# LSTM steps with a recurrent input: high passes of three gates, not two, ahead of the first low pass

### What is the reference?

```python
def step(carry, x_t):                       # one LSTM step, hidden size 128
    h, c = carry
    g = x_t @ Wih.T + h @ Whh.T + bias
    i, f, gg, o = jnp.split(g, 4, axis=-1)
    c = sigmoid(f) * c + sigmoid(i) * tanh(gg)
    h = sigmoid(o) * tanh(c)
    return (h, c), None
...
h = relu(einsum('ts,bsh->bth', adj, x @ Wg0 + bg0))
h = relu(einsum('ts,bsh->bth', adj, h @ Wg1 + bg1))
for p in range(1, 5):                       # windows of p rows; the last row gets the LSTM's result
    nw = T // p
    wins = h[:, :nw * p, :].reshape(B * nw, p, H)
    last = lstm_last(Wih[p-1], Whh[p-1], bih[p-1], bhh[p-1], wins)
    h = h.at[:, arange(nw) * p + (p - 1), :].set(last.reshape(B, nw, H))
```

### What does the change do?

A step with j > 0 now issues the high passes of gates I, G and F, then waits for the low half, then the low passes of I, G and F; gate O follows as before. Ahead of it were the high passes of I and G alone. The number of matmuls and the steps with j = 0 stay as they were.

```diff
-                    for m, z in gates[:2]:
+                    ahead = 2 if j == 0 else 3
+                    for m, z in gates[:ahead]:
                         if apart[k] and gates_before[k] + m >= 4:
                             pe.wait_ge(sa(g, "a_gate"), i * TG + gates_before[k] + m - 3)
                         term(g, k, m, z, src, *v, j == 0, True, 0)
...
-                    for m, z in gates[:2]:
+                    for m, z in gates[:ahead]:
                         term(g, k, m, z, src, *v, j == 0, True, 1).then_inc(sa(g, "a_gatep"), 1)
-                    for m, z in gates[2:]:
+                    for m, z in gates[ahead:]:
                         if apart[k]:
                             pe.wait_ge(sa(g, "a_gate"), i * TG + gates_before[k] + m - 3)
                         term(g, k, m, z, src, *v, j == 0, True, 0)
```

### What did one profiled run look like?

One profiled execution on the slowest core, in us unless ns is written; L12 is line 12 of the kernel. 1 busy time (PEld: TensorE's weight loads), 2 busy tenths in 40 slices (PEclk: granted clock), 3 DMA queues, 4 the chain that ended last, 5 costly groups with the idle time before them and its releaser, 6 DMA issues. The chain is left out here.

```text
span 1387.3 us, 27428 instructions
## 1 busy us (share of the span) xinstructions
PE 1268.5 (91%) x8454; PEld 1123.1 (81%) x8454; DVE 1020.0 (74%) x2911; ACT 802.8 (58%) x1756; POOL 436.9 (31%) x546
## 2 busy tenths in 40 slices
PE   2899999999999999999997999979999899997998
PEld 2778787787877878778786877869998799985998
DVE  6677877778777787777875999967775688856675
ACT  3575775756757577575775777722221677752332
POOL 3121312213112131121311222268885333312332
PEclk7899999999999999999999999999999899987999
DMA  9200000000000000000000000000000000000222
GB/s 273 69 1 1 1 1 0 0 0 0 0 0 0 0 0 0 0 0 1 0 1 0 1 0 0 1 1 0 0 0 1 0 0 0 0 1 23 76 68 76
DMA packets 24696, 20.72 MB, mean 15 GB/s; under 512 B 1744, under 2 KB 20304, under 8 KB 24400
## 3 DMA queue, kind: packets, MB, share of 16 engines
q1 hardware_dynamic: 24656, 20.21, 5.1%
HBM read 11.82 MB, written 8.39 MB: 15 GB/s over the span
## 5 line engine op out<-in xcount | busy, mean ns | idle before, releaser
L579 ACT ACTIVATE gate<-ps,b_lstm 128x256 f32<-128x256 f32 (+2 forms) x624 | 300.8, 558 | 42.3 <-PE ps L606 42.0
L604 PE MATMUL ps<-H_hi,w_hi 128*128 128x256 f32 (+2 forms) x624 | 212.5, 342 | 30.0 <-ACT gate L579 18.2
L605 PE MATMUL ps<-H_hi,w_lo 128*128 128x256 f32 (+2 forms) x624 | 205.2, 330 | 0.0
L606 PE MATMUL ps<-H_lo,w_hi 128*128 128x256 f32 (+2 forms) x624 | 195.0, 333 | 6.7 <-DVE H_lo L548 6.5
L477 POOL TENSOR_TENSOR hid_lo<-hid,hid_hi 128x256 fp32r<-128x256 f32 (+2 forms) x96 | 88.1, 917 | 345.5 <-DVE hid L545 345.5
L604 PEld LDWEIGHTS ps<-H_hi,w_hi 128*128 128x128 f32 x624 | 117.5, 188 | 56.1 <-ACT gate L579 25.5
L589 ACT ACTIVATE tanh_c<-cell 128x512 f32<-128x512 f32 (+2 forms) x176 | 90.4, 514 | 124.0 <-DVE cell L538 82.8
L606 PEld LDWEIGHTS ps<-H_lo,w_hi 128*128 128x128 f32 x624 | 115.1, 189 | 22.5 <-DVE H_lo L548 10.3
L605 PEld LDWEIGHTS ps<-H_hi,w_lo 128*128 128x128 f32 x624 | 117.7, 189 | 7.9
L604 PE MATMUL ps<-hid_hi,w_hi 128*128 128x256 f32 (+2 forms) x384 | 119.1, 316 | 0.8 <-DVE hid_hi L544 0.8
L605 PE MATMUL ps<-hid_hi,w_lo 128*128 128x256 f32 (+2 forms) x384 | 117.3, 312 | 0.0
(11 more groups left out here) (199 smaller groups left out, 3295.6 us busy)
## 6 DMA issues: line engine op xcount, KB each, us to landing
out<-x SPq DMA_DIRECT2D x32, 256.0 KB, 2.3
w_raw<-in_WihT SPq DMA_DIRECT2D x1, 1024.0 KB, 8.3
w_raw<-in_WhhT SPq DMA_DIRECT2D x1, 1024.0 KB, 8.5
wqkvT<-in_WqkvT SPq DMA_DIRECT2D x1, 192.0 KB, 5.2
w_sb<-in_W SPq DMA_DIRECT2D x1, 192.0 KB, 4.8
ends_row<-in_src_row SPq DMA_DIRECT2D x1, 128.0 KB, 3.5
ends_row<-in_dst_row SPq DMA_DIRECT2D x1, 128.0 KB, 4.3
x<-in_x_in SPq DMA_DIRECT2D x8, 0.5 KB, 10.4
```

The costliest lines, as they stand in the source:

```text
L579: nc.scalar.activation(gate[:, g, z, 0:w * GB], gate_bank(g, k, m)[:, 0:w * GB], ACT.Tanh if z == G else ACT.Sigmoid, bias=b_lstm[:, 4 * ( ...
L604: nc.tensor.matmul(dst, w_hi[:, src, p - 1, z], v_hi, start=start, stop=False)
L605: return nc.tensor.matmul(dst, w_lo[:, src, p - 1, z], v_hi, start=False, stop=False)
L606: return nc.tensor.matmul(dst, w_hi[:, src, p - 1, z], v_lo, start=False, stop=stop)
```

### What were the times without the change?

| | |
|---|---|
| time, median of 3 runs (range) | 1389.29 us (1384.57 to 1389.65) |
| time of the profiled execution, and its span | 1389.11 us, 1387.3 us |
| TensorE matmul (PE) busy | 1268.5 us, 91% |
| VectorE (DVE), ScalarE (ACT), GpSimd (POOL) busy | 74%, 58%, 31% |
| ACT idle before a gate activation (line 579), and released by PE's low pass (line 606) | 42.3 us, 42.0 us |
| PE idle before high passes on `H_hi` (line 604), and released by an ACT gate | 30.0 us, 18.2 us |
| LSTM passes in the trace | about 53 to 735 us |

### Did it help?

Change in run time: +0.56%.

The kernel with three gates' high passes ahead takes 1395.74 us (median of 7 runs, 1392.76 to 1397.41) against 1387.36 us (7 runs, 1384.57 to 1389.65): a ratio of 1.0056, 95% interval 1.0043 to 1.0070. It is 0.56% slower by this ratio, and 8.4 us by the medians. The profiled execution has a span of 1395.6 us (1387.3 before). PE's busy time (1269.9 against 1268.5 us) and granted clock (0.975 against 0.973 in the mean, 1.00 over the LSTM in both) are alike.

What follows compares the result with a forecast made beforehand. In the LSTM no engine limits alone; the path changes between ScalarE and PE (busy 91%). Terms of 0.29, 0.30 and 0.23 us sum to 0.82 a turn, 6.6 us over 8 turns, taken as 6: 1395 us, range 1388 to 1400.

Steps and rivals of the forecast that it cites:

- this mechanism: Where ScalarE stands waiting for gate I, two more matmuls ahead delay I: 0.46 us, or 0.30 at 336 and 0.23 at 256 columns.
- little of the 9.4 us: PE's wait for the low half, 9.4 us, bounds the idle-time gain; little reaches the end, as PE then waits for ScalarE.
- the last of p = 2: First of group 0's three steps a turn: gate I late by 0.46 - 0.17 = 0.29 us.
- the last of p = 3: Second of group 0's three steps a turn: gate I late by 0.30 us.
- the last but one of p = 4: Third of group 0's three steps a turn: gate I late by 0.23 us.
- small slacks: Allowance over the LSTM's 8 turns for which the summed loss of 6.6 us was taken as 6 us.
- ScalarE takes the gates without a gap: In group 0's three steps ScalarE takes four gates without a gap, so F coming earlier returns nothing.
- The way to the other side: PE's freed time moves the next input products, saving most of 9.4 us; delays of I hide behind the other group's tanh; about 1382 us.

### Why was the prediction right, and where it missed?

**The cause of the loss.** The change makes gate I wait for two more matmuls, and this costs where ScalarE has nothing else to do and the low half is there before the two matmuls are done: four steps in each turn of the batch, and three in the last, where the two matmuls fit into a wait of 0.41 us for the low half. Putting three gates ahead in those four steps of a turn alone took 1396.56 us, as much as the full change (1395.74); sparing just those four took 1387.58, the time of before (1387.95 beside it). The prediction of 1395 us, slower by 0.4%, named this mechanism, its place on ScalarE's chain, and a size of 6 us, where the medians differ by 8.4. Its chances still put a change within 0.5% (0.52) ahead of a loss beyond that (0.40); the ratio measured is 1.0056, and its interval (1.0043 to 1.0070) lies on both sides of that border.

**The gain that did not come.** The prediction said that little of the 9.4 us that PE waits for the low half would reach the end, as PE runs into a wait for ScalarE. With the four costly steps spared, that wait fell to 2.1 us, and PE waited 6.0 us more for VectorE's `H_hi` and 2.0 us more for ScalarE's gates: nothing was left, for PE only came earlier to a wait that ends elsewhere. Most of the added wait is for VectorE, which the prediction did not name; VectorE in turn waits for ScalarE's tanh ahead of `H_hi` (24.8 us in all, before and in this run). The Trainium skill, "Perfetto Trace Analysis", section "Identifying the Most-Contended Engine", says to work first on the engine with the highest occupancy, judging TensorE by its matmul FLOPs and by the busy share of its weight loads. By the weight loads it is PE over the whole kernel (81%, VectorE 74%). Here a shorter wait on that engine was not enough: 7.3 us less of it left the time at a ratio of 1.0003 (0.9991 to 1.0015), since PE's other waits grew by 8.0 us.

**A term missed.** The prediction added up three steps of group 0 in a turn where gate I comes late: the last of p = 2 with 0.29 us, the last of p = 3 with 0.30 and the last but one of p = 4 with 0.23. There is a fourth: group 1's last step of p = 4, which put ScalarE 0.23 to 0.24 us further behind in each of the first seven turns. Before, ScalarE went from the copy into `u`, which is for the next turn, straight into that step's gates, since I was ready just when it was done (386.34 + 0.60 = 386.94 us), so the row showed no idle time to go by. Of the three places the prediction did name, the second showed no idle time either; its sign is that PE's low passes there start at 354.65 us, and ScalarE's gates at 355.01. The fourth was to be found the same way, in the timeline of PE before:

```profile
386.62 0.40 PE L606 MATMUL ps<-hid_lo,w_hi 128*128 128x256 f32 x2
```

Here the low passes start 0.32 us ahead of ScalarE's gates, and one of 256 columns takes 0.28 us.

**A term mis-sized.** The first of these steps, the last of p = 2, cost 0.16 us instead of 0.29. The prediction took the gap that PE already loses there ahead of the low pass (0.17 us) off the two matmuls (0.46 us). It left out that the first pass after a gap is slower: 0.50 us, as the run that left gate I on time, with F's high passes behind I's low pass, shows it alone, against 0.39 us in a stream. With three gates ahead there is no gap and the 0.11 us come back: 0.46 - 0.17 - 0.11 = 0.18. The Trainium skill, "TensorE: Matmul & The Clock Gate", section "Step-by-step: what each phase is for", says that in a stream one matmul's drain is hidden under the next one's fill, and that a lone matmul can't hide it. The trace agrees that matmuls overlap in a stream: a pass takes 0.39 us to its end, and the next starts 0.23 us after it. What makes the first pass after a gap 0.11 us longer, no run here shows.

**How the errors met.** The four steps measured 0.16, 0.34, 0.20 and 0.21 us in a turn, 0.9 us, where the sum of three had 0.82: the missed fourth term more than made up for what the first had too much. In the LSTM 6.9 us were lost, where the forecast took 6 "for small slacks" that were not there; the sum of 6.6 was closer. The medians differ by 8.4 us, with an interval of 6.0 to 9.7 us (0.0043 and 0.0070 of 1387.36). That the time itself came within 1 us of the forecast is in part luck: 6 us were added to a median of 1389.29 us from three runs, and over seven runs it is 1387.36. What lies outside the LSTM is not put down to this change: from the last LSTM gate to the end, nearly all of it the later layers with the same instructions, the profile before took 651.4 us, the one after 654.2, and the one with F's high passes behind I's low pass 646.9.

**ScalarE takes the gates without a gap.** The prediction said that F's earlier low pass returns nothing for that reason. The four gates took 2.42 us before and 2.43 after at the first place, 1.84 and 1.83 at the second, 1.57 in both at the third and the fourth: right.

**The way to the other side.** That delays of I are hidden and most of the 9.4 us is saved (about 1382 us) did not come about in either half: even with the four costly steps spared the time was 1387.58 us.

### What carries over to other kernels?

In a chain of engines that serve two groups in turn, work moved ahead of a wait is not free: ask which result behind that wait the next engine is standing for, and let that one be finished first. A row of the consumer that shows no idle time may be one that is served just in time; compare when the producer ends and when the consumer starts before calling such a step hidden. A wait that shrinks is a gain only if the wait after it on the same engine does not grow: add up all of them.

### What did the runs show of the hardware?

- The clock fell after short waits, though not each time. With four gates' high passes ahead, PE waited 1.06 and 0.43 us with little work between (1.51 us busy in 3.0), and the clock was then granted at 0.52 from 88.4 to 91.8 us, near the lower of its levels, 1.2 of 2.4 GHz: passes on 336 columns came every 0.28 us instead of 0.15. It happened in two of eight turns, though waits of the same length stood there in other turns too (1.06 and 0.43 us at 355.7 us, with no drop), and each time cost 1.5 us; what decides between the turns stays open. The Trainium skill, "TensorE: Matmul & The Clock Gate", section "What's actually happening", has two states, 1.2 and 2.4 GHz, chosen by how busy the array has been recently. The passes' two spacings agree with two levels.
- From the last LSTM gate to the end, nearly all of it the three untouched layers, the six profiles took between 646.9 and 654.2 us, at a granted clock of 0.95 to 0.97; over the LSTM its mean was 1.00 in all six. That spread is nearly the whole effect, so the stage that was changed had to be compared row by row, and the medians over many runs.
